# Where four LSTM steps and a weight quantisation stand between two stages of a mixer kernel

## The edit

Steps 16 to 19, the last four of the second chunk, leave the tile loop and become the first four of `TAIL`, which has sixteen steps now. Their part is turned in the loop at slot `NTT - 4`. Behind the loop the 36 products nobody reads and the turning of the first part are gone; the step sequence begins at once. The first part of the last chunk (steps 20 and 21) is combined, turned and split within step 19, the later ones within steps 20, 22, 24, 26 and 28 (`TURN_X`). The six operations of the weight quantisation, which stood ahead of the steps, stand behind steps 17, 18, 19, 20 and 21; the turning of the quantised weights moves from steps 22, 24 and 26 to 24, 26 and 28. Some small preparations for layer 2 move from steps 28 and 29 to 21 and 23.

```diff
--- before.py
+++ after.py
@@ -46,22 +46,24 @@
 PART_OF = [p for p, (c, s0, n) in enumerate(PARTS) for _ in range(n)]
 SLOT_OF = {}
 for _c in range(1, CHUNKS):
-    for _j in range(STEPS_OF[_c - 1]):
+    for _j in range(STEPS_OF[_c - 1] - (SPLIT[_c - 1][-1] if _c == CHUNKS - 1 else 0)):
         SLOT_OF[STEP0[_c - 1] + _j] = CHUNK_TILE[_c] + 10 + 2 * _j
 STEP_AT = {slot: step for step, slot in SLOT_OF.items()}
 GROUP_AT = {n - 2: g for g, n in enumerate(FIRST_TILE)}
 PART_AT = {SLOT_OF[s] - 2: p for p, (c, s, n) in enumerate(PARTS) if s in SLOT_OF}
+PART_AT[NTT - 4] = next(p for p, (c, s, n) in enumerate(PARTS) if s not in SLOT_OF)
 COMBINE_AT = [(at - (2 if PARTS[p][2] == 4 and k == 0 else 1), p, k) for at, p in PART_AT.items() for k in range(2)]
 TAIL = [s for s in range(S) if s not in SLOT_OF]
 TAIL_PARTS = {s: p for p, (c, s, n) in enumerate(PARTS) if s not in SLOT_OF}
 L1_TURNS = [range(0, 4), range(4, 6), range(6, 9)]
-TURN_L1 = [TAIL[0] + 2, TAIL[0] + 4, TAIL[0] + 6]
+TURN_X = {s - (1 if s == STEP0[-1] else 2): p for s, p in TAIL_PARTS.items() if s > TAIL[0]}
+TURN_L1 = [STEP0[-1] + 4, STEP0[-1] + 6, STEP0[-1] + 8]
 SLOTS = max(NTT, max(STEP_AT)) + 2
 TURNED = []
 for _n in range(-2, SLOTS):
     TURNED += [("g", GROUP_AT[_n])] if _n in GROUP_AT else []
     TURNED += [("x", PART_AT[_n])] if _n in PART_AT else []
-TURNED += [("x", p) for p in TAIL_PARTS.values()]
+TURNED += [("x", p) for p in TURN_X.values()]
 TURN = {what: k for k, what in enumerate(TURNED)}
 WCOL = 2176
 DOWN0 = 4 * H0
@@ -628,6 +630,10 @@
                 at = slice((s - PARTS[p][1]) * P, (s - PARTS[p][1] + 2) * P)
                 if s == PARTS[p][1]:
                     pe.wait_ge(turned_lo, TURN["x", p] + 1)
+                if s == TAIL[0] + 2:
+                    pe.wait_ge(gates_done, TAIL[0] + 1)
+                    pe.wait_ge(ht_lo_done, NTT)
+                    pe.wait_ge(y_done, NTT)
                 need(pe, gate_done, 4 * (s - TAIL[0] - 2))
                 for g in GATES:
                     to, hi, lo = gate_at(s, g, 2), wx_hi[:, block_of(g, P)], wx_lo[:, block_of(g, P)]
@@ -653,18 +659,20 @@
                 last.then_inc(l1T_mm, 1)
 
             pe.wait_ge(h0_done, NTT)
-            keep_awake(36)
-            turn_x1(TAIL_PARTS[TAIL[0]])
             gate_inputs(TAIL[0])
             for s in TAIL:
                 gate_states(s)
-                if s + 2 in TAIL_PARTS:
-                    turn_x1(TAIL_PARTS[s + 2])
+                if s == STEP0[-1] - 1:
+                    keep_awake(4)
+                if s in TURN_X:
+                    turn_x1(TURN_X[s])
+                if s == STEP0[-1] - 1:
+                    keep_awake(4)
                 if s % 2 == 1 and s < S - 1:
                     gate_inputs(s + 1)
                 if s in TURN_L1:
                     turn_l1(TURN_L1.index(s))
-                elif s - 1 not in TURN_L1 and s < S - 1:
+                elif s - 1 not in TURN_L1 and s < S - 1 and s != STEP0[-1] - 1:
                     if s > TURN_L1[-1]:
                         pe.wait_ge(l1_kept, 3)
                     keep_awake(2)
@@ -1052,12 +1060,13 @@
                 to = l1_hi[:, some.start:some.stop, :] if b < 2 else l1_down[:]
                 nc.scalar.copy(to.rearrange("p n d -> p (n d)"), GV[3][:, 0:len(some) * P]).then_inc(l1_kept, 1)
 
-            high_x1(TAIL_PARTS[TAIL[0]])
             for s in TAIL:
                 gate_tanh(s)
+                if s == STEP0[-1] - 1:
+                    high_x1(TURN_X[s])
                 cell_tanh(s)
-                if s + 2 in TAIL_PARTS:
-                    high_x1(TAIL_PARTS[s + 2])
+                if s in TURN_X and s >= STEP0[-1]:
+                    high_x1(TURN_X[s])
                 if s in TURN_L1:
                     high_l1(TURN_L1.index(s))
 
@@ -1550,12 +1559,9 @@
             def step_t(s):
 
                 k = s - TAIL[0]
-                if s + 3 in TAIL_PARTS and PARTS[TAIL_PARTS[s + 3]][2] == 4:
-                    combine(TAIL_PARTS[s + 3], 0)
-                if s + 2 in TAIL_PARTS:
-                    if PARTS[TAIL_PARTS[s + 2]][2] == 2:
-                        combine(TAIL_PARTS[s + 2], 0)
-                    combine(TAIL_PARTS[s + 2], 1)
+                if s in TURN_X:
+                    combine(TURN_X[s], 0)
+                    combine(TURN_X[s], 1)
                 dve.wait_ge(gate_done, 4 * k + 1)
                 dve.scalar_tensor_tensor(out=uv[:, 1, :], in0=gact[:, 1, :], scalar=1.0, in1=cell[:],
                                          op0=ALU.add, op1=ALU.mult).then_inc(uv_done, 1)
@@ -1568,12 +1574,12 @@
                 dve.wait_ge(tcell_done, s + 1)
                 dve.scalar_tensor_tensor(out=hT[:, block_of(s + 1, P)], in0=gact[:, 2, :], scalar=1.0, in1=tcell[:],
                                          op0=ALU.add, op1=ALU.mult).then_inc(slot_done, 1)
+                if s in TURN_X:
+                    low_x1(TURN_X[s])
                 if s % BS == BS - 1:
                     dve.wait_ge(slot_done, s + 2)
                     dve.tensor_reduce(maxima[:, block_of(s // BS, 1)], hT[:, (s - 3) * P + P:(s + 1) * P + P], X, ALU.max,
                                       apply_absolute_value=True).then_inc(part_max, 1)
-                if s + 2 in TAIL_PARTS:
-                    low_x1(TAIL_PARTS[s + 2])
                 if s - 1 in TURN_L1[:2]:
                     low_l1(TURN_L1.index(s - 1))
 
@@ -1586,25 +1592,33 @@
 
             raw = l1_raw.rearrange("p (g k) -> p g k", k=32)
             qv = l1_q.rearrange("p (g k) -> p g k", k=32)
-            dve.wait_ge(l1w_in, 16)
-            link(dve, dve.tensor_reduce(wscale[:, 0, :], raw, X, ALU.max, apply_absolute_value=True))
-            link(dve, dve.tensor_scalar(wscale[:, 0, :], wscale[:, 0, :], 1.0 / 7.0, TINY, ALU.mult, ALU.max))
-            link(dve, dve.reciprocal(wscale[:, 1, :], wscale[:, 0, :]))
-            link(dve, dve.tensor_tensor(qv, raw, wide(wscale[:, 1, :], 32), ALU.mult))
-            link(dve, dve.tensor_scalar(l1_q, l1_q, MAGIC, MAGIC, ALU.add, ALU.subtract))
-            dve.tensor_tensor(qv, qv, wide(wscale[:, 0, :], 32), ALU.mult).then_inc(l1q_done, 1)
-            combine(TAIL_PARTS[TAIL[0]], 0)
-            combine(TAIL_PARTS[TAIL[0]], 1)
-            low_x1(TAIL_PARTS[TAIL[0]])
+
+            def quantise_l1(s):
+
+                if s == TAIL[1]:
+                    dve.wait_ge(l1w_in, 16)
+                    link(dve, dve.tensor_reduce(wscale[:, 0, :], raw, X, ALU.max, apply_absolute_value=True))
+                if s == TAIL[2]:
+                    link(dve, dve.tensor_scalar(wscale[:, 0, :], wscale[:, 0, :], 1.0 / 7.0, TINY, ALU.mult, ALU.max))
+                    link(dve, dve.reciprocal(wscale[:, 1, :], wscale[:, 0, :]))
+                if s == TAIL[3]:
+                    link(dve, dve.tensor_tensor(qv, raw, wide(wscale[:, 1, :], 32), ALU.mult))
+                if s == TAIL[4]:
+                    link(dve, dve.tensor_scalar(l1_q, l1_q, MAGIC, MAGIC, ALU.add, ALU.subtract))
+                if s == TAIL[5]:
+                    dve.tensor_tensor(qv, qv, wide(wscale[:, 0, :], 32), ALU.mult).then_inc(l1q_done, 1)
+
             for s in TAIL:
                 step_t(s)
-                if s == S - 4:
-                    link(dve, dve.tensor_scalar(ysT[:], prm("condT"), P ** -0.5, None, ALU.mult))
-                    link(dve, dve.tensor_scalar(col(LEAK2), prm("alpha"), -2.0, 2.0, ALU.mult, ALU.add))
-                if s == S - 3:
+                quantise_l1(s)
+                if s == S - 11:
                     link(dve, dve.tensor_reduce(col(TMP), prm("rhsT"), X, ALU.max, apply_absolute_value=True))
                     link(dve, dve.tensor_scalar(col(RSC), col(TMP), TINY, 1.0 / 127.0, ALU.max, ALU.mult))
                     link(dve, dve.reciprocal(col(TMP), col(RSC)))
+                    link(dve, dve.tensor_scalar(ysT[:], prm("condT"), P ** -0.5, None, ALU.mult))
+                if s == S - 9:
+                    link(dve, dve.tensor_scalar(col(LEAK2), prm("alpha"), -2.0, 2.0, ALU.mult, ALU.add))
+                if s == S - 3:
                     link(dve, dve.tensor_scalar(f1[:, 2, :], prm("rhsT"), col(TMP), MAGIC, ALU.mult, ALU.add))
                     link(dve, dve.tensor_scalar(f1[:, 2, :], f1[:, 2, :], MAGIC, None, ALU.subtract))
                 if s == S - 2:
```

## The computation

```python
x = x + _L0_ffn_ref(_L0_cond_ref(x, cond_1024, ...), L0_ffn_norm_scale, L0_ffn_w_router, L0_ffn_w_up, L0_ffn_w_down)
x = x + _L1_ffn_ref(_L1_cond_ref(x, cond_1024, L1_cond_Wx, L1_cond_Wh, L1_cond_b), L1_ffn_w_gate, L1_ffn_w_up, L1_ffn_w_down)
...
# _L0_ffn_ref
out = jnp.sum(yk * c[..., None], axis=2)          # two experts' rows for each token
return out + skip
...
# _L1_cond_ref
def step(carry, xw_t):
    prev_h, prev_c = carry
    a = xw_t + prev_h @ Wh
    i = jax.nn.sigmoid(a[:, :Hdim])
    f = jax.nn.sigmoid(a[:, Hdim:2 * Hdim])
    o = jax.nn.sigmoid(a[:, 2 * Hdim:3 * Hdim])
    g = jnp.tanh(a[:, 3 * Hdim:])
    next_c = f * prev_c + i * g
    next_h = o * jnp.tanh(next_c)
    return ((next_h, next_c), next_h)
...
# _L1_ffn_ref
def lpbq_dequant(w):
    O, I = w.shape
    qmax = 2.0 ** (W_BITS - 1) - 1.0
    wb = w.reshape(O, I // BLOCK, BLOCK)
    s = jnp.maximum(jnp.max(jnp.abs(wb), axis=-1, keepdims=True) / qmax, 1e-12)
    wq = jnp.clip(jnp.round(wb / s), -qmax - 1.0, qmax) * s
    return wq.reshape(O, I)
```

## The kernel as it stood

| | |
|---|---|
| time, median of 3 runs | 799.72 us (798.38 to 800.28) |
| the profiled execution | 797.69 us, span 795.9 us |
| busy: TensorE / VectorE / ScalarE / GpSimd | 581.7 / 559.8 / 467.5 / 252.3 us |
| shares of the chain that ended last | TensorE 45%, VectorE 19%, ScalarE 15%, GpSimd 7% |

### One profiled run, no edit

One profiled execution on the slowest core, in us unless ns is written; L12 is line 12 of the kernel. 1 busy time (PEld: TensorE's weight loads), 2 busy tenths in 40 slices (PEclk: granted clock), 3 DMA queues, 4 the chain that ended last, 5 costly groups with the idle time before them and its releaser, 6 DMA issues.

```text
span 795.9 us, 12780 instructions
## 1 busy us (share of the span) xinstructions
PE 581.7 (73%) x3586; PEld 493.8 (62%) x3586; DVE 559.8 (70%) x1371; ACT 467.5 (59%) x1049; POOL 252.3 (32%) x260
## 2 busy tenths in 40 slices
PE   6659999999999996779600017776767879998860
PEld 5548998999899995668400013453545668777750
DVE  6788876757666655759779885768575676677762
ACT  4545665666565652669799856784433546665530
POOL 0777754000640007400000000001762740176374
PEclk9999999999999999989955559998856979999995
DMA  8938633112331112100000004000112322245341
GB/s 330 359 127 298 198 99 89 31 45 58 98 84 32 32 28 72 35 0 1 0 0 0 0 3 155 2 1 10 51 46 64 106 90 78 83 131 153 92 136 62
DMA packets 67248, 65.25 MB, mean 82 GB/s; under 512 B 8304, under 2 KB 56944, under 8 KB 67184
## 3 DMA queue, kind: packets, MB, share of 16 engines
q1 hardware_dynamic: 58992, 47.52, 19.2%
q0 software_dynamic: 8192, 16.92, 7.1%
HBM read 31.34 MB, written 33.07 MB: 81 GB/s over the span
## 4 chain that ended last, share of the span: by engine, by line
PE 45%; DVE 19%; ACT 15%; POOL 7%; issue 7%; DMA 5%; SPq 1%; POOLq 0%; DVEq 0%; ACTq 0%
PE bank L567 4%; POOL xrows L2020 4%; PE bank L555 4%; PE bank L877 3%; ACT gate_s L1096 3%; PE bank L546 3%; PE bank L548 3%; PE bank L547 3%; PE bank L590 2%; ACT gate_s L1108 2%; POOL xrows L1985 2%; DMA xg<-xrows 2%; PE bank L853 2%; PE bank L855 2%; PE bank L854 1%
## 5 line engine op out<-in xcount | busy, mean ns | idle before, releaser
L2020 POOL DMA_INDIRECT xrows<-hsrow,idx x64 | 63.0, 984 | 255.8 <-DVE idx L1349 236.9
L1999 POOL DMA_INDIRECT hrow<-yrows,idx x64 | 62.5, 977 | 160.6 <-DMA yrows<-ysb 142.0
L2033 POOL DMA_INDIRECT hsrow<-yrows,idx x64 | 60.5, 945 | 78.1 <-DMA yrows<-ysb 59.2
L1985 POOL DMA_INDIRECT xrows<-hrow,idx x64 | 66.0, 1031 | 40.8 <-DVE idx L1349 21.6
L567 PE MATMUL bank<-wall,hT_hi 128*128 (+1 forms) x255 | 78.4, 342 | 0.2 <-DVE wall L1314 0.2
L877 PE MATMUL bank<-wall,hT_hi 128*128 x170 | 62.1, 365 | 16.0 <-DVE hT_lo L1904 11.3
L1465 DVE SCALAR_TENSOR_TENSOR h<-bank,xg,silu 128x352 f32<-128x352 f32 x85 | 49.5, 582 | 21.9 <-ACT silu L994 17.5
L679 PE MATMUL bank<-con,tiny 128*1 128x128 f32 x5 | 1.7, 331 | 83.0 <-DVE tiny L1618 83.0
L1899 DVE TENSOR_TENSOR h<-bank,gelu 128x256 f32<-128x256 f32 x85 | 36.0, 423 | 33.2 <-ACT gelu L1252 30.1
L994 ACT ACTIVATE silu<-bank,xg 128x352 f32<-128x352 f32 x85 | 48.2, 567 | 16.2 <-PE bank L548 15.9
L546 PE MATMUL bank<-wall,xg_hi 128*128 x170 | 56.2, 330 | 1.8 <-DVE xg_lo L1451 1.8
(11 more groups left out here) (314 smaller groups left out, 1958.3 us busy)
## 6 DMA issues: line engine op xcount, KB each, us to landing
yrows<-ysb SPq DMA_DIRECT2D x170, 64.0 KB
xrows<-zeros SPq DMA_DIRECT2D x11, 792.0 KB, 8.9
xg<-xrows SPq DMA_DIRECT2D x19, 264.0 KB, 3.0
xg<-xrows SPq DMA_DIRECT2D x19, 256.0 KB, 3.3
wall_raw<-in_w_up SPq DMA_DIRECT2D x8, 352.0 KB, 11.3
tok<-in_x SPq DMA_DIRECT2D x4, 512.0 KB, 9.2
wall_raw<-in_w SPq DMA_DIRECT2D x2, 1024.0 KB, 6.5
out<-orow SPq DMA_DIRECT2D x8, 256.0 KB, 2.2
```

The lines of the kernel that those rows point to most:

```text
L1985: nc.gpsimd.indirect_dma_start(out=xrows[c], out_offset=bass.IndirectOffsetOnAxis(ap=idx[:, k, s:s + 1], axis=0), in_=hrow[:, s, :], in_of ...
L1999: nc.gpsimd.indirect_dma_start(out=yg[:, k, s - STEP0[c], :], out_offset=None, in_=yrows[c], in_offset=bass.IndirectOffsetOnAxis(ap=idx[:, ...
L2020: nc.gpsimd.indirect_dma_start(out=xrows3[c], out_offset=bass.IndirectOffsetOnAxis(ap=idx[:, k, s:s + 1], axis=0), in_=hsrow[:, s, :], in_ ...
L2033: nc.gpsimd.indirect_dma_start(out=yg3[q % 4][:, k, j, :], out_offset=None, in_=yrows3[c], in_offset=bass.IndirectOffsetOnAxis(ap=idx[:, k ...
```

## Forecast, written ahead of the run

TensorE was taken to pace the tiles until about 296 us, then serial LSTM steps after a gap. Step 20 coming 9.4 us earlier, less 2 us on the recurrence, gave 7.4 us net: 792.3 us, range 789.0 to 796.0.

## On the chip

The edit saved 0.68% of the run time.

The changed kernel took 793.39 us (median of 4 runs, 792.68 to 795.0), the kernel before 799.05 us (median of 4, 797.93 to 800.28): a ratio of 0.9932 with a 95% interval of 0.9909 to 0.9954, so 3.7 to 7.3 us faster. The profiled execution took 792.68 us, its span is 790.9 us, 5.0 us less than before.

The account below looks back on a forecast made before the run.

Parts of the forecast that it names:

- The steps stop costing the tile loop 8.4 us: Tile loop: four steps leaving take out 9.7 us, about 1.3 us stays, so the last tile comes some 8.4 us earlier.
- The gap holds the four steps and step 20 comes 9.4 us earlier: Gap behind the loop: inputs and four 2.9 us steps reach 300.6 us; step 20 starts near 302.9 instead of 312.3 us.
- The gathers no longer decide: Gap: the first gathered part is there by about 297 us, before the four steps end at 300.6 us.
- Passes and preparations between steps give back 2 us: LSTM steps: quantisation (5.5 us) and small preparations mostly fit VectorE's waits; with combines and maxima they cost an estimated 2 us.
- The rival, a clock that falls during the steps and makes it 802 us: LSTM steps without long filler: lower clock adds 0.5 us per state product, 1.3 us for inputs; about 802 us; slower 0.04.

## Afterwards

### Why the prediction was right, and where its terms were off

**The main cause.** The kernel was made 5.7 us faster (799.05 to 793.39 us) because four serial LSTM steps (16 to 19) went from the tile loop of layer 0, a stretch in which TensorE sets the pace, into the gap behind it, in which the gathers keep the kernel waiting anyway, and because the quantisation that had stood in that gap went between the steps. From the last tile's down product to step 20 it took 17.2 us before, without these steps, and 16.5 us with all four inside. What they had cost TensorE in the tile loop came off: the last tile's down product began 6.6 us earlier (288.47 instead of 295.11 us), of which 0.75 us was a difference of the two traces ahead of the change.

**Both halves are needed.** That is what the runs showed most clearly. With only the quantisation taken out of the gap the kernel took 800.37 us, a ratio of 1.000 to the kernel before: VectorE then stood idle for 5.90 us waiting for gathered rows and could combine only 1.7 us sooner. Some 3 us of that run I estimate as the price of a lower clock, so with the clock held this half may be worth about 2 us; that was not run. With only the steps moved and the quantisation ahead of them as one block it took 803.6 us; with TensorE's clock held up by unread products through that block 800.62 us, a ratio of 1.0009. In both of these VectorE first waited some 5 us for the weights of layer 1 to land and then quantised for 5.5 us, while step 17 could not start. Together the halves give 5.7 us: the steps fill the wait for the gathers and for the weights, and the passes of the quantisation fit largely between the steps.

**Point by point.** The forecast of 792.3 us with a gain of 7.4 us had the right mechanism and was 1.1 us too hopeful; the time lies inside the stated 789.0 to 796.0 us.

- *The steps stop costing the tile loop 8.4 us.* Too much: 6.6 us, or 5.9 us without the offset of the traces. The sum had let TensorE run on at full pace once relieved. It did not; it stood idle 1.79 us until VectorE had combined the gathered rows of steps 16 to 19, and 0.87 us for the last output bank to be read. With these rows combined and turned three slots sooner, the last down product came 2.2 us earlier, 8.8 us ahead of the kernel before. So this is the mis-sized term, and what it lacked is the wait for the combines.
- *The gap holds the four steps and step 20 comes 9.4 us earlier.* Within the gap the sum was right: steps 16 to 19 were 2.9 us apart as taken (290.69, 293.54, 296.48, 299.41 us), and from step 19 to step 20 it was 5.5 us, against 5.2 us in the sum. Step 20 came 7.4 us earlier because all of it started later than summed.
- *The gathers no longer decide.* Right: the first combine of the last chunk began at 299.90 us with no wait ahead of it, 7.4 us behind the first gather.
- *Passes and preparations between steps give back 2 us.* Right in size: 2.2 us between step 20 and the end of step 31. Nearly all of it, 1.9 us, lies in one place. Behind step 21 VectorE has the last pass (1.35 us), four small preparations (some 1.0 us) and the combine of the next part (1.26 us) in a row, and step 23 came 4.8 us behind step 22 instead of 2.9 us. With the pass and preparations one step later, these two steps were 2.9 us apart, but the next two 4.4 us. There splitting off the low half of the next inputs (0.42 us), the pass and the preparations, 2.8 us together, made the step 1.4 us longer, so VectorE had about 1.4 us free between those two steps, and what exceeds it is paid at either place.
- *The rival, a clock that falls during the steps and makes it 802 us.* It did not come in the changed kernel: the clock was 1.00 in every 5 us stretch from 280 to 345 us. The clock did act elsewhere. It cost about 3 us where the steps stood behind a block of VectorE (803.6 against 800.62 us). Where turning the rows of steps 16 to 19 earlier had won 2.2 us, it fell twice in the profiled execution, and two steps took 1.4 and 1.0 us longer than in the changed kernel. The change even gained by the clock: before, step 20's input products ran in stretches with a mean clock of 0.90 and 0.76 and took 2.7 us; with the gap filled to its end by unread products they took 1.5 us and the last step ended 0.75 us earlier. That is 0.75 to 1.2 us by the rows; the one execution of that kernel took 796.52 us, 3.0 us under the median of the kernel before, so its time does not exclude more. The Trainium skill, "TensorE: Matmul & The Clock Gate", section "What's actually happening", says that the gate has only a half and a full rate and that activity releases it. The traces agree: with the steps alone moved, TensorE did nothing from 295 to 300 us, and in stretches of 1 us the clock was 1.00 until 298 us, 0.76 in the next and 0.50 behind it, so the value between is the mean of a stretch that holds the change. Where the loop had ended 2.2 us earlier, TensorE was busy without a break from 314 to 317 us, and from 317 us the clock was 1.00 again.

**What stays open.** Why the clock fell in some executions and not in others behind nearly the same wait is not settled. Whether the 2.2 us of the earlier turning can be kept was not tried: that kernel took 793.65 us, no less than the change. Nor was the quantisation alone run with the clock held, or the changed kernel without its remaining unread products.

### What to carry to other kernels

A gap that waits for transfers is worth as much as the work that can be put into it from a stretch that is bound by an engine; count it from the last product of the one stretch to the first of the next, with and without the work. If the gap already holds something, find out by taking it out alone whether it is the cause of the gap or only its tenant. And when an engine is relieved, look for the second one: here VectorE's combines took back 1.8 us as soon as TensorE was faster, and between two serial steps VectorE, which is not the engine that sets their pace, had only some 1.4 us to give.

### What the runs showed of the hardware that was not expected

- The same wait, two clocks. In the changed kernel TensorE stood idle for 2.27 us ahead of turning the gathered rows of step 24, and the granted clock stayed at 1.00; with the loop ended 2.2 us earlier it stood idle for 2.28 us at the same point of the program, and the clock was 0.50 from 314 to 316 us, with state products of 2.08 us instead of 1.16 us. There the next step came 4.4 us later instead of 2.9 us, and the clock fell once more, at 334 us. So the length of a wait alone does not tell what the clock will do, and a fall can cost about as much as an earlier start wins. This compares one profiled execution of each.
- Most gathers of 128 rows occupied GpSimd for 0.94 us and the next followed 1.25 us after it, so the four that a part of two steps needs took 5.0 us. Some beside a wide pass of VectorE took longer, up to 2.09 us (at 303.94 us in the changed kernel, beside the 128x1152 product at 303.86 us); whether the pass is the cause was not tried. With only the quantisation taken out of the gap, where VectorE was waiting for it, the first combine began 6.2 us behind the first gather (298.75 and 304.96 us), 2.5 us behind the start of the fourth. The Trainium skill, "DMA: Bandwidth & Descriptors", section "Anatomy of one DMA — SWDGE (gpsimd) path", gives about 2 us of fixed cost for such a transfer, most of it completion; the 2.5 us here, issue included, lie near that, and how much of it is completion no run shows.
